# The row sums of a recurrent scan are kept in PSUM instead of SBUF

### Which function is being tuned?

```python
def step(s, inp):
    q_, w_, k_, v_, a_, b_ = inp
    sa = jnp.einsum('bhij,bhj->bhi', s, a_)
    s = s * w_[:, :, None, :] + sa[..., None] * b_[:, :, None, :] + v_[..., None] * k_[:, :, None, :]
    return (s, jnp.einsum('bhij,bhj->bhi', s, q_))
...
_, y = jax.lax.scan(step, s0, (qt, wt, kt, vt, at, bt))
```

### What does the change do?

`sa` is allocated as a PSUM tensor of two banks in place of an SBUF tensor; half h of the row sums takes the first 32 elements of bank h. The instructions, their order and their waits are the same.

```diff
-        sa = sb("sa", [P, HS * GH])
+        sa = ctx.enter_context(nc.psum_tensor("ps_sa", [P, 2, BANK], F32))
...
             def outer_u_b(h, vec_b):
 
                 shape = [P, HALF_I, GH, HS]
-                u = sa[:, h * HALF_I * GH:(h + 1) * HALF_I * GH].rearrange("p (i h) -> p i h", h=GH)
+                u = sa[:, h, 0:HALF_I * GH].rearrange("p (i h) -> p i h", h=GH)
...
             def sum_a(t, tau, h):
                 dve.wait_ge(prod_ready[h], t + 1)
-                dve.tensor_reduce(sa[:, h * HALF_I * GH:(h + 1) * HALF_I * GH],
+                dve.tensor_reduce(sa[:, h, 0:HALF_I * GH],
                                   prod[:, tau % 4, h, 1, :].rearrange("p (r j) -> p r j", j=HS), AX_X, ALU.add).then_inc(sa_link, 1)
```

### Where does the old version spend its time?

How to read it: one execution, slowest core, us unless ns; L and a number is a source line. 1 busy time by engine, 2 the same in 40 slices (tenths; PEclk the granted TensorE clock), 3 DMA queues, 4 the chain that set the end, 5 groups by cost and what they waited for, 6 DMA issues and landing times. The chain is left out here.

```text
span 1412.2 us, 17325 instructions
## 1 busy us (share of the span) xinstructions
PE 1085.9 (77%) x4544; PEld 752.3 (53%) x4544; DVE 1001.1 (71%) x2052; ACT 389.1 (28%) x793; POOL 615.4 (44%) x613
## 2 busy tenths in 40 slices
PE   7999985978886276777676771660689999999995
PEld 6888873545554122222222220450578888888884
DVE  2676666589988499999999995868554545554532
ACT  2333330465555200000000000330244344434431
POOL 0000000012212489999999995733663233323321
PEclk9999995988998599999999996675699999999998
DMA  3322330011111432211222005120353344334112
GB/s 106 89 82 74 89 115 14 15 38 38 67 45 37 98 38 45 45 29 17 45 45 45 0 7 179 45 75 0 133 176 83 73 108 120 83 74 106 31 20 75
DMA packets 108387, 91.87 MB, mean 65 GB/s; under 512 B 55396, under 2 KB 100072, under 8 KB 108200
## 3 DMA queue, kind: packets, MB, share of 16 engines
q1 hardware_dynamic: 91944, 78.54, 19.7%
q0 software_dynamic: 7680, 10.49, 4.5%
q10 hardware_dynamic: 8704, 2.10, 1.0%
HBM read 68.83 MB, written 24.38 MB: 66 GB/s over the span
## 5 line engine op out<-in xcount | busy, mean ns | idle before, releaser
L1758 PE MATMUL ps_ffn<-ffn_w,ffn_xT 128*128 x960 | 236.5, 396 | 3.5 <-DVE ffn_xT L1851 3.5
L1000 PE MATMUL ps_scan<-scan_outer,ident 128*128 128x512 f32 x256 | 142.7, 640 | 100.0 <-DVE scan_outer L1012 100.0
L1758 PEld LDWEIGHTS ps_ffn<-ffn_w,ffn_xT 128*128 128x128 f32 x960 | 177.2, 191 | 41.7 <-issue 4.4
L1030 DVE TENSOR_TENSOR scan_prod<-ps_scan,scan_vec 128x1024 f32<-128x1024 f32 x128 | 155.3, 1213 | 9.4 <-PE ps_scan L1000 9.4
L1857 DVE TENSOR_TENSOR ffn_hid_f<-ps_ffn,ffn_silu 128x512 f32<-128x512 f32 x80 | 55.2, 691 | 128.7 <-PE ps_ffn L1758 76.0
L1000 PEld LDWEIGHTS ps_scan<-scan_outer,ident 128*128 128x128 f32 x256 | 43.7, 195 | 188.6 <-DVE scan_outer L1012 181.5
L997 PE MATMUL ps_scan<-scan_kv,ident 128*128 128x512 f32 x256 | 141.2, 634 | 3.4 <-POOL scan_kv L954 0.8
L1012 DVE TENSOR_TENSOR scan_outer<-scan_sa,scan_vec 128x512 f32<-128x512 f32 x128 | 131.3, 1026 | 2.2
L954 POOL TENSOR_TENSOR scan_kv<-scan_vec 128x1024 f32<-128x1024 f32 x64 | 128.5, 2009 | 1.0 <-DMA scan_vec<-scan_rows 0.7
L1778 PE MATMUL ps_ffn<-ffn_w,ffn_hid 128*128 x320 | 123.4, 419 | 4.2 <-DVE ffn_hid L1861 3.3
L1369 ACT ACTIVATE out_sq<-out_yc 128x512 f32<-128x512 f32 x8 | 5.0, 630 | 415.9 <-DVE out_yc L1414 415.9
(11 more groups left out here) (354 smaller groups left out, 2227.3 us busy)
## 6 DMA issues: line engine op xcount, KB each, us to landing
raw<-in_w SPq DMA_DIRECT2D x27, 1024.0 KB, 5.4
scan_vec<-scan_rows SPq DMA_DIRECT2D x28, 320.0 KB, 7.2
tok_xT_in<-in_xT SPq DMA_DIRECT2D x32, 256.0 KB, 2.8
tok_x_in<-in_x SPq DMA_DIRECT2D x32, 256.0 KB, 2.7
scan_rows<-mix_scan SPq DMA_DIRECT2D x8, 768.0 KB, 3.6
scan_rows<-mix_v_raw SPq DMA_DIRECT2D x8, 256.0 KB, 2.1
scan_rows<-mix_scan SPq DMA_DIRECT2D x8, 256.0 KB, 2.2
y_rows<-scan_y ACTq DMA_DIRECT2D x32, 64.0 KB, 4.9
```

Source lines behind the costliest of these rows:

```text
L1000: pe.matmul(ps[:, h, :], c.ident[:], outer[:, h, :], start=False, stop=True, skip_group_check=True).then_inc(added[h], 1)
L1030: dve.tensor_tensor(prod[:, tau % 4, h].rearrange("p m (i e) -> p m i e", e=GC), state, vecs, ALU.mult).then_inc(prod_ready[h], 1)
L1758: last = pe.matmul(ps_up[:, s % 2, m, :], xT[:, t % 2, a, k, :], w13[:, bass.ds(slots[t], 1), m, b, k, h * HN:(h + 1) * HN].rearrange("p o ...
```

### How fast was the old version?

| | |
|---|---|
| time, median of 3 runs (range) | 1414.22 us (1409.35 to 1414.62) |
| the profiled execution's own time | 1413.88 us |
| its span | 1412.2 us |
| busy in the whole span | PE 77%, DVE 71%, POOL 44%, ACT 28% |
| 600 to 700 us (scan), busy of 100 us | DVE 97.73, POOL 94.74, PE 71.79, ACT 0 |
| granted clock of TensorE, 600 to 700 us | 0.98 |
| `products`, L1030, 128x1024, x128 | 155.3 us, mean 1213 ns |
| `outer_u_b`, L1012, 128x512, x128 | 131.3 us, mean 1026 ns |
| `sum_a`, L1035, 128x512 to 128x32, x128 | 87.0 us, mean 680 ns |

### Did it help?

Run time went down by 3.1%.

| | before | after |
|---|---|---|
| time, median | 1414.3 us (1409.35 to 1414.62, 4 runs) | 1367.01 us (1366.09 to 1371.14, 4 runs) |
| the profiled execution's own time | 1413.88 us | 1367.04 us |
| its span | 1412.2 us | 1365.3 us |
| first to last row sum of the scan (starts) | 493.7 to 854.8, 361.1 us | 495.5 to 807.6, 312.1 us |

The ratio of the times is 0.9685, with a 95% interval of 0.9666 to 0.9704: the kernel is 3.1% faster, 47.3 us by the medians. The last row of the table is the cleanest measure of the scan; it holds nothing of what comes before or after it.

The account below looks back on a forecast made before the run. The prediction took VectorE to bound the scan: outer products give back 45 us, less 2 us for waits and PSUM access, so 1414 - 43 = 1371 us, between 1364 and 1388.

Parts of the forecast that it names:

- VectorE sets the pace: In the scan VectorE, busy 97.7 of 100 us, bounds each 5.62 us step, 64 steps; PE at 72 can follow.
- The outer product falls from about 1.04 to 0.69 us, for 45 us: Two outer products a scan step each fall from about 1.04 us to 0.69, 45 us over 64 steps.
- An operation with one PSUM source does not exclude GpSimd: VectorE operations in the scan with both sources in SBUF exclude GpSimd while reading; one with a PSUM source does not.
- GpSimd's step falls to about 4.5 us, under VectorE's 4.9: GpSimd's scan step, about 5.6 us, regains 0.59 and an estimated 0.5 us, falling to about 4.5, under VectorE's new 4.9.
- I take off 2 us for new waits and a slower write or read of PSUM: Allowance on the scan's gain: 2 us lost to new waits and slower PSUM access.
- The other side: the outer product stays held all the same and the moved operands cost more, 1427 us: Rival: outer product keeps 1.03 us, moved operands add 0.2 us a step, 1427 us; slower by over 0.5% had chance 0.03.

### Why was the prediction right?

The main cause: in the kernel before, VectorE's outer product (the row sums times b) read both its sources from SBUF, and it and GpSimd's instructions, which read and write SBUF, held each other up. The 128 outer products took 1026 ns in the mean where they need 686 (43.5 us in all), and VectorE, busy for 97.7 of 100 us, had no gap in which to hide it. With one source in PSUM the hold is gone. The proof from the other side: with the row sums left in SBUF and only GpSimd's instructions made small (so that part of the output is not computed), the outer product took 697 ns and the kernel 1365.05 us, where the full change gave 1367.01.

The forecast was 1371 us, in a range of 1364 to 1388; measured were 1367.01 us.

- "VectorE sets the pace": right for the changed kernel. Its step fell from 5.62 to 4.91 us; the forecast said 4.9. Cutting GpSimd's work small in the changed kernel left the step at 4.90 us. Before the change GpSimd was as full as VectorE: its first add began at 604.54, 0.38 us after the product that it needs was done (604.16), so the 5.62 us were a step that the two engines, each held by the other, shared.
- "The outer product falls from about 1.04 to 0.69 us, for 45 us": right, 1026 to 686 ns, 43.5 us. The evidence stood in the trace of before: in the last step, where GpSimd was idle when it began, the product took 0.68 us. A single row of the same instruction in other company told more than the mean of 128.
- "An operation with one PSUM source does not exclude GpSimd": right. With only the outer product's source in PSUM (a fixed tile of zeros, the row sums written to SBUF and left out of the result) the kernel took 1364.48 us; with only the row sum's output in PSUM and the zeros in SBUF it took 1411.68 us, beside 1411.79 us before. The place of the write is worth 8 to 9 ns a row sum, the place of the read the whole gain.
- "GpSimd's step falls to about 4.5 us, under VectorE's 4.9": its direction was right, its size off, and the room that it promised is not there. The first add fell from 1697 to 1256 ns and the second (256 elements) from 1056 to 726 ns, 0.77 us a step in place of the 1.09 us taken (0.59 and 0.5). The forecast took the time from the end of the outer product to the end of the add, 1.11 us, for the add's own; free, it takes 1.25, so 0.14 us of it passed beside the product that held it (which part of the add that is, no run shows). The five GpSimd instructions now sum to 2014 + 1256 + 726 + 399 + 306 = 4701 ns a step, and each of the last three starts 0.08 us after the end of the one before (5.0 us in 64), which makes about 4.9 us in all. In a steady step its product of v and k ends at 605.56, VectorE's product that the first add waits for at 605.50, and the add starts at 605.59: GpSimd just keeps up. That VectorE still sets the pace is shown by the run with GpSimd's work cut small, where the first row sum and the last lie 312.1 us apart as they do with the full work.
- "I take off 2 us for new waits and a slower write or read of PSUM": this term was wrong. The write to PSUM did cost 1.2 us in all, but new waits did not come; old ones went. VectorE's products waited 9.4 us for TensorE before and 2.2 us after. Against that stand 4.5 us lost outside the scan, in stages that the change does not touch. These two, neither of them forecast, nearly cancel, and that the whole came within 4 us of the forecast is luck to that extent.
- "The other side: the outer product stays held all the same and the moved operands cost more, 1427 us": it did not happen; the outer product took 686 ns, and the row sum rose by 9 ns and not by 50.

The Trainium skill, page "SBUF — State Buffer", section "Who interferes with whom", states that a VectorE instruction with two SBUF inputs contends with a GpSimd instruction that reads SBUF, since its second input comes through a read interface that both share. One with at most one SBUF input, outside the modes that use both ports, does not contend with GpSimd, by the same section. It adds that the issue order decides which of the two is blocked. The traces agree. Before, the outer product that began while GpSimd's instruction ran ended 0.55 us after it (605.13 for 604.58) and took 1.05 us; where it began first, GpSimd's small add grew from 0.32 to 0.69 us. That a GpSimd instruction which only writes SBUF would be spared, as the section also says, no run here shows.

### What carries over to other kernels?

Where VectorE and GpSimd are both busy and one of VectorE's two-source operations is longer than at a moment when GpSimd rests, put one of its sources in PSUM, if a bank is free; here it was the small one that is broadcast. Here it was the read that had to move, not the write. Look for the hold in the durations and not in the waits or the busy shares: no wait was recorded for it, and the engines were busy for 97.7 and 94.7 of 100 us before and for 98.5 and 94.7 after, though a step took 5.62 us before and 4.91 after. Only the same instruction in other company gave it away. The gain ends where GpSimd's own work fills the step: here that was only just not the case.

### What did the runs show of the hardware?

TensorE's granted clock was steadier in the faster scan. Windows of the kernel before (busy us of PE, PEld, DVE, ACT, POOL with their counts, then PEclk, DMA share, GB/s), and below of the changed one:

```profile
510.00:600.00 90.00, 64.32 (x125) 21.91 (x124) 86.88 (x95) 0.00 (x0) 84.59 (x80) 0.96 0.23 35
600.00:700.00 100.00, 71.79 (x144) 24.29 (x142) 97.73 (x107) 0.00 (x0) 94.74 (x90) 0.98 0.21 32
```

```profile
510.00:600.00 90.00, 68.21 (x148) 25.64 (x146) 88.63 (x111) 0.00 (x0) 85.21 (x92) 1.00 0.23 36
600.00:700.00 100.00, 74.59 (x162) 28.41 (x162) 98.54 (x123) 0.00 (x0) 94.69 (x102) 1.00 0.31 47
```

Before, a mean of 0.96 to 0.98 comes of short dips to the lower of the two levels (1.2 GHz for 2.4). One of them in the timeline of the kernel before:

```profile
633.29 1.86 PE L1000 MATMUL ps_scan<-scan_outer,ident 128*128 128x512 f32 x2 [1.63 <-DVE scan_outer L1012]
...
634.94 1.91 PE L997 MATMUL ps_scan<-scan_kv,ident 128*128 128x512 f32 x2
635.18 1.23 DVE L1030 TENSOR_TENSOR scan_prod<-ps_scan,scan_vec 128x1024 f32<-128x1024 f32 x1 [0.29 <-PE ps_scan L1000]
...
637.86 1.22 DVE L1030 TENSOR_TENSOR scan_prod<-ps_scan,scan_vec 128x1024 f32<-128x1024 f32 x1 [0.74 <-PE ps_scan L1000]
```

The pair of matmuls takes 1.86 us where it takes 1.12 at the full clock, and the two products behind it wait 0.29 and 0.74 us. The waits of this kind come to 5.1 of the 7.2 us given back (the 9.4 us of before less 3.87 and 0.41 in the first step), and over 580 to 620 and 660 to 700 us, where there is none, the granted clock is 1.00. In all four profiles with a step of 4.9 us the clock stood at 1.00 from 510 to 800 us, and PE was busy for 75 to 76 of the 100 us from 700 on; in both with a step of 5.62 us (before, and row sum to PSUM with the outer product from SBUF) it was 0.96 to 0.98, and PE was busy for 70 of them. What of the faster step does it is open; no run was made to tell.

The second surprise is how little the place of a source costs by itself: the shortest outer product with both sources in SBUF took 679 ns, the shortest with one in PSUM 677 ns.
